# Attention scores in two row tiles of 64 rows and 128 streamed columns

**Profiler page.** How to read it: one execution, slowest core, us unless ns; L and a number is a source line. 1 busy time by engine, 2 the same in 40 slices (tenths; PEclk the granted TensorE clock), 3 DMA queues, 4 the chain that set the end, 5 groups by cost and what they waited for, 6 DMA issues and landing times. The chain is left out here.

```text
span 1179.3 us, 19220 instructions
## 1 busy us (share of the span) xinstructions
PE 806.0 (68%) x5756; PEld 626.4 (53%) x5756; DVE 825.6 (70%) x2123; ACT 485.7 (41%) x932; POOL 564.2 (48%) x674
## 2 busy tenths in 40 slices
PE   3763904667676757999988288878888507999900
PEld 2323901333334645777766067666667406999900
DVE  1893819999993665888886468898887505656557
ACT  1873504544443333444443155444443104666500
POOL 1000325666563456777876431344444652666621
PEclk9885555887887558999999589898888557999955
DMA  4535992776730125543330500000000012232142
GB/s 112 192 144 72 331 354 100 209 186 152 194 93 22 43 46 116 90 98 86 71 71 1 154 1 2 1 20 20 20 20 20 26 48 55 67 83 73 52 139 75
DMA packets 83669, 108.00 MB, mean 92 GB/s; under 512 B 18497, under 2 KB 51060, under 8 KB 81409
## 3 DMA queue, kind: packets, MB, share of 16 engines
q1 hardware_dynamic: 65024, 77.73, 25.3%
q0 software_dynamic: 6992, 26.92, 5.9%
q10 hardware_dynamic: 11568, 2.31, 1.6%
HBM read 73.60 MB, written 34.24 MB: 91 GB/s over the span
## 5 line engine op out<-in xcount | busy, mean ns | idle before, releaser
L1239 POOL TENSOR_TENSOR xa_hid_lo<-xa_hid,xa_hid_hi 128x512 fp32r<-128x512 f32 x96 | 134.6, 1417 | 51.1 <-ACT xa_hid_hi L1169 50.9
L1169 ACT ACTIVATE xa_hid_hi<-xa_hid 128x512 fp32r<-128x512 f32 x128 | 79.9, 632 | 116.5 <-DVE xa_hid L1206 115.8
L710 POOL TENSOR_TENSOR qs<-state,qrep 128x512 f32<-128x512 f32 x64 | 80.5, 1268 | 66.0 <-PE ps_o L764 40.2
L1206 DVE SCALAR_TENSOR_TENSOR xa_hid<-xa_ps_h,xa_gates 128x512 f32<-128x512 f32 x128 | 85.3, 685 | 35.9 <-PE xa_ps_h L1114 28.2
L775 PE MATMUL ps_g<-wsel,esel 128*16 128x512 f32 x64 | 43.2, 764 | 93.6 <-POOL wsel L718 93.4
L2015 POOL DMA_INDIRECT mixed_scr<-mo_y,mo_where x78 | 76.8, 985 | 42.2 <-POOL mo_where L2012 30.3
L764 PE MATMUL ps_o<-qs,ident 128*128 128x256 f32 x256 | 86.0, 495 | 0.0
L764 PEld LDWEIGHTS ps_o<-qs,ident 128*128 128x128 f32 x256 | 60.4, 248 | 45.7 <-issue 33.9
L668 ACT ACTIVATE state<-ps_state 128x256 f32<-128x256 f32 x128 | 42.2, 381 | 92.1 <-DVE ps_work L734 90.5
L2093 ACT ACTIVATE mo_gel<-mo_ps_h,mo_b 128x256 f32<-128x256 f32 x156 | 61.7, 475 | 39.4 <-PE mo_ps_h L2047 39.3
L2056 PE MATMUL mo_ps_y<-bT,mo_gel 128*128 x624 | 75.9, 275 | 0.0
(11 more groups left out here) (282 smaller groups left out, 2384.6 us busy)
## 6 DMA issues: line engine op xcount, KB each, us to landing
slots_scr<-empty_rows POOLq DMA_DIRECT2D x17, 1056.0 KB, 5.8
krep<-k_scr SPq DMA_DIRECT2D x64, 256.0 KB, 4.8
qrep<-q_scr SPq DMA_DIRECT2D x64, 256.0 KB, 7.5
xa_gates<-gate_scr SPq DMA_DIRECT2D x8, 2048.0 KB, 14.8
mo_rows<-slots_scr SPq DMA_DIRECT2D x39, 132.0 KB, 2.2
mo_mixed<-mixed_scr SPq DMA_DIRECT2D x8, 512.0 KB, 3.9
xs<-in_x_dram SPq DMA_DIRECT2D x8, 256.0 KB, 3.1
k_scr<-kT SPq DMA_DIRECT2D x8, 256.0 KB, 9.2
```

Of the source, the lines that this page charges most:

```text
L710: nc.gpsimd.tensor_tensor(qs[hc % 2][:, :, t % HC, :], kept[t % 2][:], qrep[c % 2][:, :, t % CH, :], ALU.mult).then_inc(qs_made, 1)
L1169: nc.scalar.activation(hid_hi[m % NS][:], hid[m % NB][:], ACT.Identity).then_inc(high, 1)
L1206: nc.vector.scalar_tensor_tensor(out=hid[m % NB][:], in0=ps_h[m % NB][:], scalar=0.0, in1=gates[j][:, m // XC, :], op0=ALU.max, op1=ALU.mu ...
L1239: nc.gpsimd.tensor_tensor(hid_lo[m % NS][:], hid[m % NB][:], hid_hi[m % NS][:].bitcast(F32), ALU.subtract).then_inc(low_pool, 1)
```

**Starting point.**

| | us |
|---|---|
| median of three runs | 1186.04 |
| lowest and highest | 1183.43, 1187.36 |
| the profiled execution's own time | 1181.0 |
| its span | 1179.3 |
| TensorE busy in matmuls (PE) | 806.0 (68%) |
| VectorE (DVE) | 825.6 (70%) |
| ScalarE (ACT) | 485.7 (41%) |
| GpSimd (POOL) | 564.2 (48%) |
| score matmuls, 256 records of 442 ns | 74.3 |

**Task.**

```python
def attention(x, w_qkv, b_qkv, w_o, b_o):
    B, T, D = x.shape
    dh = D // N_HEADS
    qkv = x @ w_qkv + b_qkv
    q, k, v = jnp.split(qkv, 3, axis=-1)
    ...
    scores = jnp.einsum('bqhd,bkhd->bhqk', q, k) / jnp.sqrt(jnp.float32(dh)).astype(x.dtype)
    probs = jax.nn.softmax(scores, axis=-1)
    ctx = jnp.einsum('bhqk,bkhd->bqhd', probs, v).reshape(B, T, D)
    return ctx @ w_o + b_o
```

**Modification.** Two changes of layout and one of the matmul. The keys' buffer keeps two column blocks in place of four: block r goes to column block r modulo 2. Each score matmul of 128 rows and 256 columns becomes two, one on the upper 64 rows and one on the lower 64, of 128 columns each, with the same stationary columns cut to those rows. The scores and probabilities get a leading index for the pair of blocks, so the two halves of a score lie in different banks of PSUM. The operations of VectorE and ScalarE on them keep their shapes and walk the same number of elements; the turned pieces are the same ones, found at another place.

```diff
@@ -1312,9 +1312,9 @@
         xh = mem("xh", [P, TILES, D], 1) * 2
         h1T, = mem("h1T", [P, GB, 2, S], 1)
         qx = mem("qx", [P, GB, RG, S])
-        kx = mem("kx", [P, GB, RG, S])
+        kx = mem("kx", [P, GB, 2, S])
         vx = mem("vx", [P, GB * 2, RG, 32])
-        prob = mem("prob", [P, 2 * UB, RG, S], NU)
+        prob = mem("prob", [P, 2, 2 * UB, 2, S], NU)
         pT = mem("pT", [P, RG, P], UB)
         bv_wide = pT[0][:, 0, :]
         top = mem("top", [P, 2 * UB * RG])
@@ -1338,7 +1338,7 @@
         start, = mem("start", [P, 2, TILES], 1)
         slot_f = mem("slot_f", [P, 2, TILES])
         slot_i = [ctx.enter_context(nc.sbuf_tensor(f"at_slot_i{i}", [P, 2, TILES], I32)) for i in range(2)]
-        ps_s = bank("ps_s", [P, 2 * UB, RG, S], 2)
+        ps_s = bank("ps_s", [P, 2, 2 * UB, 2, S], 2)
         ps_p = bank("ps_p", [P, RG, P], UB)
         ps_c, = bank("ps_c", [P, 512], 1)
         ps_m, = bank("ps_m", [P, 512], 1)
@@ -1524,10 +1524,12 @@
                     pe.wait_ge(shifted, n - 1)
                 for b in range(UB):
                     for hp in range(2):
-                        last = nc.tensor.matmul(
-                            ps_s[u % 2][:, b * 2 + hp, :, :].rearrange("p r s -> p (r s)"),
-                            qx[j][:, u * UB + b, 2 * hp:2 * hp + 2, :].rearrange("p h s -> p (h s)"),
-                            kx[j][:, u * UB + b, :, :].rearrange("p r s -> p (r s)"), start=True, stop=True)
+                        for rp in range(2):
+                            rows = slice(64 * rp, 64 * rp + 64)
+                            last = nc.tensor.matmul(
+                                ps_s[u % 2][:, rp, b * 2 + hp, :, :].rearrange("p r s -> p (r s)"),
+                                qx[j][rows, u * UB + b, 2 * hp:2 * hp + 2, :].rearrange("p h s -> p (h s)"),
+                                kx[j][rows, u * UB + b, :, :].rearrange("p r s -> p (r s)"), start=True, stop=True)
                 last.then_inc(scored, 1)
 
             def turn_probs(n, u, b):
@@ -1536,7 +1538,7 @@
                     for hp in range(2):
                         last = nc.tensor.transpose(
                             ps_p[b][:, rp * 2 + hp, :],
-                            prob[u][:, b * 2 + hp, 2 * rp:2 * rp + 2, :].rearrange("p r s -> p (r s)"), w["ident"][:])
+                            prob[u][:, rp, b * 2 + hp, :, :].rearrange("p r s -> p (r s)"), w["ident"][:])
                 last.then_inc(p_turned, 1)
 
             def mix_values(n, j, u, b):
@@ -1658,7 +1660,7 @@
                 act.wait_ge(k_proj, x + 1)
                 for r in range(RG):
                     rows = slice(32 * r, 32 * r + 32)
-                    last = nc.scalar.activation(kx[j][rows, :, r, :], batches_m[rows], ACT.Identity,
+                    last = nc.scalar.activation(kx[j][rows, :, r % 2, :], batches_m[rows], ACT.Identity,
                                                 bias=cols[rows, C_QKV + 1:C_QKV + 2])
                 last.then_inc(k_read, 1)
 
@@ -1680,7 +1682,7 @@
 
             def exp(n, u):
                 act.wait_ge(shifted, n + 1)
-                pv = prob[u][:].rearrange("p x r s -> p (x r s)")
+                pv = prob[u][:].rearrange("p y x r s -> p (y x r s)")
                 nc.scalar.activation(pv, pv, ACT.Exp).then_inc(exped, 1)
 
             def read_h2(x, j):
@@ -1773,10 +1775,10 @@
             def shift(n, u):
 
                 dve.wait_ge(scored, n + 1)
-                sc = ps_s[u % 2][:].rearrange("p x r s -> p (x r) s")
+                sc = ps_s[u % 2][:].rearrange("p y x r s -> p (y x r) s")
                 nc.vector.tensor_reduce(top[u % 2][:], sc, AX.X, ALU.max).then_inc(maxed, 1)
                 dve.wait_ge(maxed, n + 1)
-                nc.vector.tensor_tensor(prob[u][:].rearrange("p x r s -> p (x r) s"), sc,
+                nc.vector.tensor_tensor(prob[u][:].rearrange("p y x r s -> p (y x r) s"), sc,
                                         top[u % 2][:].unsqueeze(2).to_broadcast([P, 2 * UB * RG, S]),
                                         ALU.subtract).then_inc(shifted, 1)
 
```

**Effect.**

| | before, us | changed, us |
|---|---|---|
| median of seven runs each | 1184.63 | 1177.44 |
| lowest and highest | 1180.47, 1187.36 | 1172.33, 1181.75 |
| span of the profiled execution | 1179.3 | 1176.9 |
| first score matmul to the end of the last mixing | 683.7 to 923.5 | 690.1 to 920.9 |

The account below looks back on a forecast made before the run. Attention was taken as a loop in which TensorE and VectorE hold each other up. 21 VectorE waits shortened by 0.6 us each gave 13 us; 1186 less 13 is 1173 us, range 1158 to 1187.

Parts of the forecast that it names:

- That the halves overlap, and by how much: Attention scores: 16 records in side-by-side pairs take about 1.04 us a unit instead of 1.99, 0.95 us less.
- switching between the tilings: Attention stage on TensorE: a cost of 0.1 us a unit set against the scores' saving, leaving 0.85 us.
- 130 ns a record: Time per 128-column record, from the turning of the probabilities: eight records in 1.04 us; used to price the new scores.
- the strongest way to the other side: Scores: row tiles do not overlap, switches cost 0.25 us a unit; 11 us more on TensorE, half showing, 1191 us.
- That TensorE is freed of 27 us: Attention scores: 0.85 us a unit saved over 32 units, 27 us of TensorE's time.
- That only a part reaches the end, through VectorE's waiting: Attention stage: VectorE keeps all its work and can win only its waits for TensorE, 10.9, 9.4 and 6.0 us.
- How much of the waiting would go: VectorE's 21 waits for TensorE in a 200 us stretch: 0.6 us off each, 13 us.
- a somewhat lower clock: Clock lower with more gaps in TensorE's work; set against perhaps 1 or 2 us won outside the 200 us stretch.
- small gains elsewhere: Gains outside the 200 us stretch of counted waits, perhaps 1 or 2 us, set against a somewhat lower clock.
- That the gain stays to the end: After attention: the later stage starts after it, so the gain stays, 1186 less 13 us.
- the predicted 13 us: Whole kernel: 13 us less, 1186 to 1173 us; faster by over 0.3% was given 0.72.

**Why the prediction was right in direction and too large.**

The kernel got faster because the two halves of the scores run side by side in TensorE. A unit's scores took 1.99 us before and 1.16 us after. The records of the two halves (a float32 matmul leaves two) start in pairs 7 ns apart, one pair of 128 columns every 0.11 us, where one record of 256 columns came every 0.22 us. With the same matmuls in an order that puts the four of the upper rows ahead of the four of the lower rows, the scores took 1.71 us, and the kernel's time was 0.9982 of that before, its interval holding 1, instead of 0.9935.

Point by point:

- That the halves overlap, and by how much: predicted 0.95 us a unit less, 0.85 us net of 0.1 us for switching between the tilings. Measured 0.83 us off the burst, 0.74 us to the start of the next work and 0.69 us to its end. The mechanism held, and nearly the size. The pace behind it, 130 ns a record, was a little long: it was taken from a length that contains the last record's run-out, and records of one half followed each other after 0.11 us. That the other order took 1.71 us, and not some 2.1 us, does not speak against the prediction's account: there, too, the halves overlapped for a part of the burst. What it priced as the strongest way to the other side, row tiles that do not overlap and 11 us more on TensorE, did not happen.
- That TensorE is freed of 27 us: the scores' busy time fell by 29.3 us (74.3 to 45.0), but TensorE's whole busy time in the stage by only 15.8 us (200.4 to 184.6).
- That only a part reaches the end, through VectorE's waiting: this was the right place to look. VectorE's work hardly changed (195.4 and 193.5 us in the stage), and its waits for TensorE are 6.4 us shorter, where the stage is 9.0 us shorter.
- How much of the waiting would go: this is the step that failed. The prediction took 0.6 us off each of 21 waits between 700 and 900 us, 13 us in all. They shrank by 4.3 us, from 26.3 to 22.0 us. Two of the three kinds shrank, by 5.1 and 3.1 us; the wait for the queries' projection grew, from 6.0 to 9.9 us.
- The clock: the prediction set "a somewhat lower clock" against small gains elsewhere. It fell from 0.90 to 0.86 between 768 and 893 us, and where it was low, the scores took 2.08 us and the turning 1.77 us just ahead of that projection. When TensorE's waits were filled with matmuls that nobody reads, the clock was 0.99, the wait for the projection was 5.4 us, and the changed kernel went from 0.9935 to 0.9858 of before, 9 us faster still.
- That the gain stays to the end: behind the stage it does (255.8 and 256.0 us from there to the end), but the changed kernel's stage began 6.3 us later. The prediction put nothing down for that, and it stays open whether the change causes it.

The clock's part does not mean that the change would have brought the predicted 13 us at a steady clock. The same filling in the kernel before took it to 0.9883, and then the two kernels were 0.25 points apart, less than their intervals, and their stages 5.8 us. VectorE was busy in 94 and 93% of the stretch from 768 to 893 us there. In three groups that also choose experts, each became 0.6 us shorter at the clock as granted, while its scores freed TensorE of 3.0 us. There TensorE and VectorE hold each other up: leaving out 30 us of VectorE's work (its reciprocals) bought 4 us before and 6 us after the change. How the missing part splits between VectorE's load and the clock stays open. With VectorE's reciprocals left out and TensorE's waits filled in both, the kernels were 4.7 us apart by their medians, with overlapping intervals.

The Trainium skill, "TensorE: Matmul & The Clock Gate", section "HAM oscillation — how this bites in real kernels", describes a kernel whose bursts of matmuls are short against its waits, so that each burst starts at the low clock. The trace agrees in part: behind a stretch in which TensorE was busy in 4.55 of 7 us, the next 5 us had a granted clock of 0.66, but here the waits were shorter than the work.

**What to carry to other kernels.**

Row tiles shorten a burst most when neighbours in the queue lie on different halves of the rows (here by 0.83 us, against 0.28 us with four matmuls of one half ahead of four of the other), so look at the order of the loop as well as the layout. Where two engines wait for each other, the sum of one's waits is not what the other's saving brings; ask which wait can grow, and look at the clock after each longer gap. Where TensorE often waits a few us, matmuls that nobody reads, put into those waits, can be worth more than a faster matmul: here 9 us in the changed kernel and 14 us in the one before.

**What the runs showed of the hardware.**

- A low clock stretches a burst as a whole. The timeline of the kernel before has one of 3.76 us, between 741 and 746 us, where the granted clock was 0.50, 1.2 of 2.4 GHz:

```profile
742.33 3.76 PE L1527 MATMUL at_ps_s<-at_kx,at_qx 128*128 128x256 f32 x8
```

- Sixteen matmul records of 64 rows and 128 columns took 1.16 us with the two halves of the rows by turns, and 1.71 us with one half ahead of the other, with the same data, banks and weights. Records of one half followed each other after 0.11 us in both; records of different halves started as little as 4 to 7 ns apart.
- VectorE's busy time in the stage rose to 199 us in both filled kernels, 4 to 6 us more than without the filling, with nearly the same instructions. Nothing was run to find out why.
